# Context turned by DMA from fp16 halves, and the query projection in groups of 1, 3, 4, 4, 4 heads

### What is the reference?

```
q = (layernorm(x) @ Wq).reshape(256, 16, 128)      # Wq 512 x 2048
k = (ctx @ Wk).reshape(4096, 16, 128)              # Wk 256 x 2048
v = (ctx @ Wv).reshape(4096, 16, 128)              # Wv 256 x 2048
q, k = rmsnorm(q, gq), rmsnorm(k, gk)
attn = softmax(q @ k.T / sqrt(128))                # for each head: 256 x 4096
x = x + (attn @ v).reshape(256, 2048) @ Wo
x = x + self_attention(layernorm(x))
out = x + experts(layernorm(x))
```

### What was edited?

- The six staging buffers go. The context has an fp32 buffer of its own for all eight chunks, loaded in eight pieces; the first Wq and Wk pieces have their own as well, and later ones lie in rooms of Wv and others.
- Each chunk is split into fp16 halves first (high part by ScalarE for chunks 0 and 1, by VectorE for the others; low part by GpSimd for five, by VectorE for three), and both halves are then turned from SBUF to SBUF by DMA transposes issued by SyncE: four for the high part of a chunk, one for the low part. TensorE's transposes of the context and the splits from PSUM go. These halves serve the weighted sums too, as before.
- The queries come in groups of 1, 3, 4, 4 and 4 heads; the first group is projected ahead of the pipeline, the others in steps -1 to 9, behind the scores of the step. ScalarE squares a group straight from PSUM, and VectorE scales it from PSUM into SBUF; the copy by ScalarE goes. They are turned in nine pieces of one or two heads.
- Wk is loaded and split in pieces of 2, 8 and 6 heads, Wv in eight pieces of 2 heads, in steps 6 to 15.

```
-WQG = 4
+Q_HEADS = ((0, 1), (1, 4), (4, 8), (8, 12), (12, 16))
+Q_PAIRS = ((0, 0, 1), (1, 1, 2), (1, 3, 1), (2, 4, 2), (2, 6, 2),
+           (3, 8, 2), (3, 10, 2), (4, 12, 2), (4, 14, 2))
+WK_HEADS = ((0, 2), (2, 10), (10, 16))
+WV_PIECES = 8
...
-        ctxT = buf("ctxT", [P, 2, KC, CTX], fp16)
+        ctxT = buf("ctxT", [P, 2, NTILE, KC, P], fp16)
         wk16 = buf("wk16", [P, 2, KC, XH * XD], fp16)
...
+        Q_UNIT = {-1: (1, 0), 0: (1, 1), 2: (2, 0), 3: (2, 1), 5: (3, 0), 6: (3, 1), 8: (4, 0), 9: (4, 1)}
+        Q_SUMS = {0: 1, 3: 2, 6: 3, 9: 4}
+        Q_SCALE = {1: 1, 4: 2, 7: 3, 10: 4}
+        Q_TURN = {-1: 0, 2: 1, 3: 2, 5: 3, 6: 4, 10: 5, 11: 6, 12: 7, 13: 8}
+        W_ORDER = [("wk", g) for g in range(len(WK_HEADS))] + [("wv", g) for g in range(WV_PIECES)]
+        W_SPLIT = {6: (1,), 9: (2,), 10: (3,), 11: (4,), 12: (5, 6), 13: (7,), 14: (8, 9), 15: (10,)}
+        C_ACT = (0, 1)
+        C_HI = {-2: 2, -1: 3, 0: 4, 1: 5, 2: 6, 3: 7}
+        C_LO_POOL = (0, 1, 3, 5, 7)
+        C_LO_DVE = (2, 4, 6)
...
+            def load_ctx(c):
+                sp.dma_start(ctx32[:, c, :, :], ctx_v[:, c * PER:(c + 1) * PER, :]).then_inc(s.ctx_in[c], 16)
+
+            def load_wq(b):
+                cols = slice(Q_HEADS[b][0] * XD, Q_HEADS[b][1] * XD)
+                sp.dma_start(wq_stage(b), wq_v[:, :, cols]).then_inc(s.wq_in[b], 16)
+
+            def load_wk(g):
+                sp.dma_start(wk_stage(g), wk_v[:, :, weight_cols("wk", g)]).then_inc(s.wk_in[g], 16)
+
+            def turn_ctx(c):
+
+                chunk_hi(sp, c)
+                for t in range(c * PER, (c + 1) * PER):
+                    sp.dma_start_transpose(ctxT[:, 0, t, :, :], ctx_hi[:, t, 0:CD]).then_inc(s.ctx_turned[c], 16)
+                chunk_lo(sp, c)
+                rows = slice(c * PER, (c + 1) * PER)
+                sp.dma_start_transpose(ctxT[:, 1, rows, :, :].rearrange("p t k r -> p (t k) r"),
+                                       ctx_lo[:, rows, :].rearrange("p t c -> p (t c)")
+                                       ).then_inc(s.ctx_turned[c], 16)
+
+            load_ctx(0)
+            load_wq(0)
+            load_wk(0)
+            load_ctx(1)
             sp.dma_start(ggT[:, 0:1], gq.rearrange("(p a) -> p a", a=1)).then_inc(s.gains_in, 16)
             sp.dma_start(ggT[:, 1:2], gk.rearrange("(p a) -> p a", a=1)).then_inc(s.gains_in, 16)
...
+            load_ctx(2)
+            turn_ctx(0)
+            load_wq(1)
+            turn_ctx(1)
+            load_ctx(3)
+            load_ctx(4)
+            turn_ctx(2)
+            load_ctx(5)
+            load_wq(2)
+            turn_ctx(3)
+            load_ctx(6)
+            turn_ctx(4)
+            load_ctx(7)
+            load_wq(3)
+            turn_ctx(5)
+            turn_ctx(6)
+            turn_ctx(7)
+            sp.wait_ge(s.q_psum, 4)
+            load_wk(1)
+            sp.wait_ge(s.q_psum, 6)
+            load_wq(4)
+            sp.wait_ge(s.q_psum, 8)
+            load_wk(2)
+            for g in range(WV_PIECES):
+                if g >= 2:
+                    sp.wait_ge(s.w_lo, len(WK_HEADS) + g - 1)
+                sp.dma_start(wv_stage[g % 2], wv_v[:, :, weight_cols("wv", g)]).then_inc(s.wv_in[g % 2], 16)
...
+            def c_lo(c):
+
+                rows = slice(c * PER, (c + 1) * PER)
+                chunk_hi(pool, c)
+                pool.tensor_tensor(out=ctx_lo[:, rows, :], in0=ctx32[:, c, :, :], in1=ctx_hi[:, rows, 0:CD],
+                                   op=ALU.subtract).then_inc(s.c_lo_g, 1)
...
+            def q_square(b):
+
+                n = (Q_HEADS[b][1] - Q_HEADS[b][0]) * XD
+                if b:
+                    act.wait_ge(s.q_ss, b)
+                for t in range(QT):
+                    act.wait_ge(s.q_psum, b * QT + t + 1)
+                    act_.activation(qsq[:, t * n:(t + 1) * n], bank[T_BANK[t]][:, 0:n], ACT.Square
+                                    ).then_inc(s.q_sq, 1)
+
+            def q_hi(u):
+
+                b, h, n = Q_PAIRS[u]
+                act.wait_ge(s.q_T, u + 1)
+                act_.activation(q16[:, h:h + n, 0, :],
+                                bank[MISC][:, 0:n * TOK].rearrange("p (h q) -> p h q", h=n),
+                                ACT.Copy, scale=ggT[:, 2:3]).then_inc(s.q_hi, 1)
 
             def w_hi(kind, g):
                 act.wait_ge(*arrived(kind, g))
...
 
             def c_hi(c):
 
...
+                act.wait_ge(s.ctx_in[c], 16)
+                act_.activation(ctx_hi[:, c * PER:(c + 1) * PER, 0:CD], ctx32[:, c, :, :], ACT.Copy
+                                ).then_inc(s.c_hi_a, 1)
...
+            def q_scale(b):
+
+                lo, hi = Q_HEADS[b]
+                n = hi - lo
+                dve.wait_ge(s.q_rms, b + 1)
+                for t in range(QT):
+                    col = lo * QT + t * n
+                    last = vec.tensor_tensor(q32[:, b % 2, t, 0:n, :],
+                                             bank[T_BANK[t]][:, 0:n * XD].rearrange("p (h d) -> p h d", h=n),
+                                             q_rs[:, col:col + n].unsqueeze(2).to_broadcast([P, n, XD]), ALU.mult)
+                last.then_inc(s.q_scaled, 1)
...
+            def q_project(b, t):
+
+                n = (Q_HEADS[b][1] - Q_HEADS[b][0]) * XD
+                pe.wait_ge(s.wq_in[b], 16)
+                if b:
+                    pe.wait_ge(s.q_scaled, b)
                 for k in range(CT):
-                    last = mm(bank[S_BANK[t] if u < QT else MISC][:, :], xn0T[:, k, t * P:(t + 1) * P],
-                              staged("wq", g)[:, k, :], start=k == 0, stop=k == CT - 1)
+                    last = mm(bank[T_BANK[t]][:, 0:n], xn0T[:, k, t * P:(t + 1) * P],
+                              wq_stage(b)[:, k, :], start=k == 0, stop=k == CT - 1)
                 last.then_inc(s.q_psum, 1)
 
...
+            def q_transpose(u):
+
+                b, h, n = Q_PAIRS[u]
+                pe.wait_ge(s.q_scaled, b + 1)
+                if u:
+                    pe.wait_ge(s.q_lo, u)
+                if h >= 8:
+                    pe.wait_ge(s.max_row, 1)
+                for c in range(n):
+                    for t in range(QT):
+                        last = nc.tensor.transpose(bank[MISC][:, (c * QT + t) * P:(c * QT + t + 1) * P],
+                                                   q32[:, b % 2, t, h - Q_HEADS[b][0] + c, :], ident[:, :])
+                last.then_inc(s.q_T, 1)
+
+            q_project(0, 0)
+            q_project(0, 1)
...
-                        pe.wait_ge(s.c_lo, 2 * (n + 3))
-                    cols = slice(j * CHUNK, (j + 1) * CHUNK)
+                        pe.wait_ge(s.ctx_turned[n + 2], (PER + 1) * 16)
+                    if opening(base) and n + 2 == SLOTS:
+                        pe.wait_ge(s.w_lo, len(WK_HEADS))
+                    tiles = slice(j * PER, (j + 1) * PER)
                     hs = head_slice(hb, i, 2)
                     split_products(bank[K_BANK[a]][:, :],
                                    lambda k: wk16[:, 0, k, hs], lambda k: wk16[:, 1, k, hs],
-                                   lambda k: ctxT[:, 0, k, cols], lambda k: ctxT[:, 1, k, cols], range(KC)
+                                   lambda k: ctxT[:, 0, tiles, k, :], lambda k: ctxT[:, 1, tiles, k, :], range(KC)
                                    ).then_inc(s.k_psum, 1)
...
+                if opening(base) and n == -1:
+                    q_transpose(0)
...
+                if opening(base):
+                    if n >= 0 and n in Q_TURN:
+                        q_transpose(Q_TURN[n])
+                    if n in Q_UNIT:
+                        q_project(*Q_UNIT[n])
```

More of the change, by code:

```diff
@@ L72, in __init__ @@
         self.gains_in = sem("gains_in")
[L73 to L78, removed]
+        self.ctx_in = [sem(f"ctx_in{c}") for c in range(NCH)]
+        self.ctx_turned = [sem(f"ctx_turned{c}") for c in range(NCH)]
+        self.wq_in = [sem(f"wq_in{b}") for b in range(len(Q_HEADS))]
+        self.wk_in = [sem(f"wk_in{g}") for g in range(len(WK_HEADS))]
+        self.wv_in = [sem(f"wv_in{g}") for g in range(2)]
         self.x1_in = sem("x1_in")
@@ L102, in __init__ @@
         self.q_psum = sem("q_psum")
-        self.q_raw = sem("q_raw")
         self.q_sq = sem("q_sq")
@@ L110, in __init__ @@
         self.q_lo = sem("q_lo")
[L112 to L117, removed]
+        self.c_hi_a = sem("c_hi_a")
+        self.c_hi_v = sem("c_hi_v")
+        self.c_lo_g = sem("c_lo_g")
+        self.c_lo_v = sem("c_lo_v")
         self.k_psum = sem("k_psum")
@@ L242, in perceiver_layer @@
         buf = pool_of(pre)
-        stage = [buf("stage0", [P, 2048], fp32)]
         x0 = buf("x0", [P, QT, DM], fp32)
-        stage += [buf(f"stage{i}", [P, 2048], fp32) for i in range(1, 5)]
+        wq_first = buf("wq_first", [P, CT, XD], fp32)
+        wk_first = buf("wk_first", [P, KC, 2 * XD], fp32)
+        ctx32 = buf("ctx32", [P, NCH, PER, CD], fp32)
```

(179 more changed lines are left out.)

63 lines of the change are left out of this document (6 added, 57 removed).

### What did one profiled run look like?

How to read it: one execution, slowest core, us unless ns; L and a number is a source line. 1 busy time by engine, 2 the same in 40 slices (tenths; PEclk the granted TensorE clock), 3 DMA queues, 4 the chain that set the end, 5 groups by cost and what they waited for, 6 DMA issues and landing times.

```text
span 1035.8 us, 22043 instructions
## 1 busy us (share of the span) xinstructions
PE 993.1 (96%) x8236; PEld 746.5 (72%) x8236; DVE 785.2 (76%) x1106; ACT 776.0 (75%) x1401; POOL 427.5 (41%) x299
## 2 busy tenths in 40 slices
PE   6896999989999999999999999999998999989998
PEld 3554677767878777787877778777787574477775
DVE  4776888886888887888888788888898356456775
ACT  3675999888898898989889898988996226434552
POOL 1674555544555555555555555555540003300000
PEclk9998999999999999999999999999999999999999
DMA  8121100000000000000000000000044540003550
GB/s 303 42 82 41 42 2 2 1 3 2 1 1 0 0 0 0 0 0 0 0 0 0 0 0 0 0 1 1 2 176 171 168 144 24 1 11 130 179 184 21
DMA packets 24054, 44.95 MB, mean 43 GB/s; under 512 B 1792, under 2 KB 12032, under 8 KB 23488
## 3 DMA queue, kind: packets, MB, share of 16 engines
q1 hardware_dynamic: 24000, 44.19, 12.4%
HBM read 43.66 MB, written 0.52 MB: 43 GB/s over the span
## 4 chain that ended last, share of the span: by engine, by line
PE 85%; DVE 6%; issue 3%; POOL 3%; ACT 2%; DMA 1%; SPq 0%; ACTq 0%; POOLq 0%; DVEq 0%
PE bank L1278 10%; PE bank L1281 10%; PE bank L1280 10%; PE bank L1129 7%; PE bank L1131 7%; PE bank L1130 7%; PE bank L1248 5%; PE bank L1249 5%; PE bank L1250 5%; PE bank L1188 3%; PE bank L1165 2%; PE bank L1229 2%; PE bank L1387 1%; PE bank L1346 1%; DVE scores L921 1%
## 5 line engine op out<-in xcount | busy, mean ns | idle before, releaser
L1278 PE MATMUL bank<-ctx_hi,p 128*128 128x257 f16 x1024 | 281.2, 275 | 0.9 <-DVE p L929 0.7
L1281 PE MATMUL bank<-ctx_hi,p 128*128 128x257 f16 x1024 | 279.1, 273 | 0.0
L1280 PE MATMUL bank<-ctx_lo,p 128*128 128x256 f16 x1024 | 277.6, 271 | 0.0
L533 POOL TENSOR_TENSOR r_key<-norm,half_neg 128x4 f32<-128x4 f32 x128 | 222.8, 1741 | 102.8 <-DVE norm L905 99.5
L525 POOL TENSOR_TENSOR ksq<-ksq 128x512 f16<-128x512 f32 x128 | 165.1, 1290 | 236.8 <-ACT ksq L627 236.8
L662 ACT ACTIVATE scores<-bank,r_key 128x256 f32<-128x256 f32 x512 | 200.3, 484 | 0.0
L896 DVE SCALAR_TENSOR_TENSOR k<-bank,k 128x512 f16<-128x512 f32 x128 | 88.2, 689 | 122.8 <-ACT k L638 121.0
L921 DVE TENSOR_TENSOR scores<-scores,maxrow 128x1024 f32<-128x1024 f32 x128 | 157.2, 1228 | 0.6
L929 DVE TENSOR_TENSOR p<-scores,p 128x1024 f16<-128x1024 f32 x128 | 155.7, 1216 | 2.1 <-ACT p L648 2.0
L674 ACT ACTIVATE scores<-scores 128x1024 f32<-128x1024 f32 x128 | 137.7, 1076 | 11.1 <-DVE scores L921 10.7
L1248 PE MATMUL bank<-q,k 128*128 (+1 forms) x512 | 140.7, 275 | 0.5 <-ACT scores L662 0.5
(11 more groups left out here) (160 smaller groups left out, 1661.1 us busy)
## 6 DMA issues: line engine op xcount, KB each, us to landing
gu_raw<-in_L_ffn_w_gate_dram SPq DMA_DIRECT2D x8, 704.0 KB, 4.9
gu_raw<-in_L_ffn_w_up_dram SPq DMA_DIRECT2D x8, 704.0 KB, 7.4
stage<-in_L_xattn_Wq_dram SPq DMA_DIRECT2D x4, 1024.0 KB, 6.2
stage<-in_ctx_dram SPq DMA_DIRECT2D x4, 1024.0 KB, 12.3
wo_x<-in_L_xattn_Wo_dram SPq DMA_DIRECT2D x1, 4096.0 KB, 15.0
wd_raw<-in_L_ffn_w_down_dram SPq DMA_DIRECT2D x8, 512.0 KB, 5.2
stage<-in_L_xattn_Wk_dram SPq DMA_DIRECT2D x2, 1024.0 KB, 7.4
stage<-in_L_xattn_Wv_dram SPq DMA_DIRECT2D x2, 1024.0 KB, 5.4
```

The source lines that it names most:

```text
L533: pool.tensor_tensor(out=r_key[:, a, :], in0=norm[:, a, :], in1=half_neg[:, 0:PER], op=ALU.pow).then_inc(s.r_ready, 1)
L1278: mm(dst[:, 0:CD + 1], p16[:, a, 0, kt, cols], ctx_hi[:, tile, 0:CD + 1], start=j == 0 and kt == 0, stop=False)
L1280: mm(dst[:, 0:CD], p16[:, a, 0, kt, cols], ctx_lo[:, tile, :], start=False, stop=False)
L1281: last = mm(dst[:, 0:CD + 1], p16[:, a, 1, kt, cols], ctx_hi[:, tile, 0:CD + 1], start=False, stop=j == NCH - 1 and kt == PER - 1)
```

### How long did it take before?

| | us |
|---|---|
| median of 3 runs (1032.05 to 1033.07) | 1032.91 |
| the profiled execution's own time | 1037.73 |
| its span | 1035.8 |
| TensorE busy in the span (96%) | 993.1 |
| VectorE busy (76%) | 785.2 |
| ScalarE busy (75%) | 776.0 |
| GpSimd busy (41%) | 427.5 |

### Did it help?

Slower: a run takes 2.6% more time than it did.

The changed kernel takes 1061.69 us (median), the kernel before 1033.43 us in the same comparison: a ratio of 1.0261, 95% interval 1.0242 to 1.0279. By the ratio it is 27 us slower, where 1016 us were predicted. One of the changed kernel's executions ran at a granted clock of 0.63 and took 1750 us; it counts in the median, but not in the ratio. Its profiled execution took 1063.85 us, with a span of 1062.1 us, 26.3 us more than before.

The account below looks back on a forecast made before the run. The prediction took the loop to be bound by TensorE, so that the gain is what step 11 comes earlier: 1032.9 - 20 (step 11 at 91 instead of 111 us) + 3 (weight splits) = 1016 us, range 1004 to 1044.

Parts of the forecast that it names:

- TensorE is freed of the context's transposes and of the wait ahead of the query's transposes: In the opening: 8.2 us of context transposes leave TensorE, and the wait of 8.1 us ahead of the query transposes should go.
- The first key product starts at about 14 us: In the opening: one head instead of four is projected before TensorE's first key product, at 22.37 us before; 8 us won.
- A chunk costs 6 us on the queue, so the last is turned at 56 us: On the queue in the opening: five turns for each of eight chunks; 6 us a chunk, an estimate, after 14 us.
- Six more steps at 5.8 us bring step 11 at 91 us: After the last chunk's key product in step 5: six more steps bring step 11 at about 91 us instead of 111.
- Ten smaller splits give back 3 us: Steps 6 to 15: ten smaller splits of weights crowd ScalarE and VectorE, for which 3 us are given back.
- What is won is what step 11 comes earlier, as the loop behind it stays the same: From step 11 on: the loop is bound by TensorE, 500.00 busy of 500, so only an earlier step 11 wins time.
- a way to the other side: On the queue: turns of 2 us make 10.5 us a chunk, step 11 at 123 us, kernel 1048 us; slower had 0.27.

### Why was the prediction wrong?

The kernel is 27 us slower (ratio 1.0261) for three reasons that the runs took away one by one: DMA turns that hold the issuing queue (11.2 us less with one turn in place of four for each chunk's high part), a wait for the last piece of Wv (7.1 us less with the pieces split by step 13), and a loop that no longer starts where it did in TensorE's instructions (9.9 us less with 94 idle instructions ahead of it). With all three taken away it took 1030.0 us, a ratio of 0.9955 to the kernel before. The runs with one turn take in other columns, so their keys are not the reference's; the amount of work is the same.

- *TensorE is freed of the context's transposes and of the wait ahead of the query's transposes.* Right. From 20 to 111 us the context's group of 8.2 us is gone, and the wait of 8.1 us is zero. But 16.6 us of waits for the turned context took their place.
- *The first key product starts at about 14 us.* Nearly: 16.3 us, 6 us earlier than before.
- *A chunk costs 6 us on the queue, so the last is turned at 56 us.* Mis-sized. SyncE held its queue for 5.0 to 5.6 us for the four turns of the high part and mostly 1.31 us for that of the low part; with the loads a chunk took 7.6 us ((69.44 - 16.34) / 7), and the last key product came at 69.4 us, 13.4 us late. It had come at 65.1 us before the change, so the 6 us won at the start were spent here.
- *Six more steps at 5.8 us bring step 11 at 91 us.* This step failed on its own: 42.5 us, or 7.1 us a step. The same six steps had taken 43.5 us in the kernel before, so the change won 1 us in them where 35 us would have won 8.7. TensorE's work in them rose from 31.6 to 34.6 us, at a higher granted clock (0.94 against 0.88), which by itself is the whole of the forecast's 35 us, and 7.9 us of waits remained. The work rose because 14.5 us of query projection stand in these steps (line 1188 of the changed kernel, steps 5 to 9) where 8.9 us had stood, the rest having been spread ahead of the pipeline and in its earlier steps; with three quarters of these products left out the six steps took 35.8 us. So the larger part of the projection was not moved into idle time: while TensorE stood waiting for turned chunks it had only the groups of three heads and the first of four to do, and the last two groups waited behind. The waits that remained were 6.0 us for GpSimd's low part of the squares and 1.9 us for VectorE's scaling. Of the 23.7 us by which step 11 came later than 91 us, these steps have 7.5, the queue 13.4, and the way from the last key product to the scores of step 5, for which the sum had nothing, 2.8. The clock took its part in the steps too: after the stop of 4.79 us ahead of the last chunk it was granted at 0.74 from 70 to 80 us, that is, in part at the lower of its two levels, 1.2 GHz, and key matmuls then started 0.43 us apart instead of 0.22.
- *Ten smaller splits give back 3 us.* Mis-sized, and of another kind: a chain of waits. Wv has two rooms, so each load waits for the split two pieces back. The last load was issued at 142.64 us, right after a split of step 14; its high part ended at 146.5 us, its low part then stood 2.4 us behind VectorE's other work and ended at 149.5 us, and TensorE stood 7.65 us, as it must have all of Wv before the loop. From the scores of step 15 to those of step 16 it took 15.2 us instead of 5.4. With all three prices taken away, steps 11 to 16 took 3.3 us more than before, close to the forecast's 3; how much of this is the splits' no run shows.
- *What is won is what step 11 comes earlier, as the loop behind it stays the same.* This is the step that left something out. The loop did not stay the same: TensorE was busy 490.91 of 500 us, with a pause in each iteration, though only the layout of the turned context that it reads is another. The change takes 94 instructions out ahead of it, and with 94 idle ones put back, in the same layout, the pauses went. In the kernel before, 64 idle instructions ahead of the loop made the same pauses and cost 9.6 us.

The prediction named a way to the other side: turns that hold the queue for 2 us each, and 1048 us. They do hold it, for about 1.25 to 1.31 us each, and one turn in place of four took 11.2 us off. The rest of the slowdown came from the stop for Wv, where the sum had 3 us, and from the loop's place, for which it had no term. And with these three prices taken away the six steps to step 11 still took 41.4 us, so that 4.7 us were won and not 20.

### What carries over to other kernels?

Price a DMA by the time that it holds the issuing queue: here a turn of 256 columns cost it 1.25 us and one of 1024 columns 1.31 us, so the count is to be kept small, or the queue sets the pace. Price a stretch by the time that it takes in the trace before: six steps that took 43.5 us were forecast at 35, and took 42.5. Work taken off an engine's wait and put behind its other work is only free where that engine was idle in the new place too. A loop whose body is long (1,750 instructions here) can change its time when nothing but the code ahead of it changes: compare the instruction queue's packets over the loop in both traces before explaining it by the data, and move it with a few idle instructions as a test.

### What did the runs show of the hardware?

- **The loop's place.** A loop of 1,750 instructions on TensorE ran with no instruction fetched between 330 and 680 us when it started at instruction 1536 (one packet in the kernel with all three edits). It fetched 32 to 34 packets of about 16 KB there (0.52 MB in 32), with a pause of 1.6 to 2.1 us per iteration, when it started at 1442 or 1600. The Trainium skill, "Runtime: NRT & Kernel Launch", section "Instruction fetch mechanics", has it that instructions are refilled in 16 KiB blocks of 256, and that a taken branch to a page outside the window that is held forces a fetch before execution goes on; the packets and pauses agree. By blocks of 256, counted from the program's start, the loop touches seven in the first case and eight in the other two. The same section of the Trainium skill puts the room of TensorE at 128 KiB, which would be eight blocks; here the loop on eight did not stay and that on seven did, and the measurement decides. Where the blocks really begin no run shows.
- **Turns.** A DMA transpose of 128 x 256 fp16 held the queue for 1.25 us (median), one of 128 x 1024 for 1.31 us, and up to 3.22 us right behind another of that size; in the opening a load took mostly 0.37 to 0.58 us. From issue to landing the turns of 256 and of 1024 columns took 2.9 and 3.2 us (medians). The Trainium skill, "DMA: Bandwidth & Descriptors", section "Rules for kernel authors", advises to coalesce small transfers into a large one; four turns in 5.05 us against one of the same amount in 1.24 us agree.
